# Transposing the triangular inverse with VectorE's 32x32 block transposes at levels 0 to 4 of the KDA and RWKV stages

**Profiler page.** The page is one execution under the profiler, slowest core; times in us unless marked ns, Lnnn a source line. Parts: engine busy times, 40 slices in busy tenths (PEclk is TensorE's granted clock), DMA queues, the critical chain, the costliest instruction groups (busy, mean ns, idle before and its releaser), DMA issues. The chain is left out here.

```text
span 6071.5 us, 124589 instructions
## 1 busy us (share of the span) xinstructions
PE 5377.8 (89%) x52876; PEld 3575.9 (59%) x52876; DVE 3374.1 (56%) x4652; ACT 2730.4 (45%) x5041; POOL 2237.4 (37%) x1391
## 2 busy tenths in 40 slices
PE   6888699855899689999999999998999988889999
PEld 5777466544666366767667676764444466554444
DVE  5665444444444278888888888885222166662221
ACT  3223344354444366666666656664111166661111
POOL 4554100001000067777777777774222200002222
PEclk8999799977899799999999999999999998889999
DMA  0000100000000000000000000001111100011111
GB/s 28 2 3 2 34 1 1 17 0 34 1 1 1 17 24 19 24 19 18 24 19 24 19 18 25 18 24 76 46 39 39 42 0 0 0 59 59 40 39 45
DMA packets 60472, 136.76 MB, mean 23 GB/s; under 512 B 11622, under 2 KB 23910, under 8 KB 58698
## 3 DMA queue, kind: packets, MB, share of 16 engines
q1 hardware_dynamic: 59978, 129.56, 6.4%
HBM read 127.03 MB, written 2.50 MB: 21 GB/s over the span
## 5 line engine op out<-in xcount | busy, mean ns | idle before, releaser
L607 PE MATMUL ps<-moe_xn_all,moe_w 128*128 128x512 f32 x1792 | 808.3, 594 | 1.7 <-DVE moe_h L720 1.7
L720 DVE TENSOR_TENSOR moe_h<-moe_silu,ps 128x512 f32<-128x512 f32 x224 | 153.8, 687 | 935.8 <-ACT moe_silu L662 928.7
L607 PEld LDWEIGHTS ps<-moe_xn_all,moe_w 128*128 128x128 f32 x1792 | 340.1, 191 | 424.5 <-issue 421.7
L1803 DVE SCALAR_TENSOR_TENSOR kda_cv<-kda_pre,kda_w_front,kda_cv 128x1024 f32<-128x1024 f32 x298 | 586.4, 1968 | 4.2 <-ACT kda_cv L1723 1.7
L662 ACT ACTIVATE moe_silu<-ps 128x512 f32<-128x512 f32 x224 | 133.8, 597 | 985.9 <-PE ps L607 985.9
L563 POOL TENSOR_TENSOR moe_h<-moe_h,moe_cb 128x512 f32<-128x512 f32 x176 | 233.9, 1329 | 696.1 <-DVE moe_h L720 696.1
L2006 POOL TENSOR_TENSOR kda_g<-kda_g,kda_f 128x512 f32<-128x512 f32 x225 | 478.8, 2128 | 15.0
L617 PE MATMUL ps<-moe_h,moe_w 128*128 128x512 f32 x896 | 420.4, 592 | 0.0
L1685 PE MATMUL ps<-kda_xn_all,kda_w_front 128*128 128x512 f32 x808 | 373.0, 605 | 27.0 <-DMA kda_w_front<-in_Kw 24.7
L2035 POOL TENSOR_TENSOR kda_cols<-kda_col,kda_g 128x512 f32<-128x512 f32 x192 | 381.7, 1988 | 17.1 <-POOL kda_f L2012 1.7
L2103 PE MATMUL ps<-kda_x_sb,kda_t 64*64 64x32 f32 x5120 | 310.1, 220 | 41.3 <-ACT kda_x_sb L2182 41.3
(11 more groups left out here) (503 smaller groups left out, 12326.2 us busy)
## 6 DMA issues: line engine op xcount, KB each, us to landing
kda_col<-kda_beta SPq DMA_DIRECT2D x34, 512.0 KB, 4.2
moe_w<-in_Mw SPq DMA_DIRECT2D x6, 2816.0 KB, 20.1
moe_cb<-kda_beta SPq DMA_DIRECT2D x64, 256.0 KB, 3.1
kda_w_front<-in_Kw SPq DMA_DIRECT2D x34, 455.0 KB, 4.3
moe_cb<-kda_beta SPq DMA_DIRECT2D x32, 224.0 KB, 3.0
kda_w_out<-in_Kw SPq DMA_DIRECT2D x32, 192.5 KB, 2.4
moe_cb<-kda_beta SPq DMA_DIRECT2D x32, 192.0 KB, 2.8
moe_cb<-kda_beta SPq DMA_DIRECT2D x32, 160.0 KB, 2.6
```

Source lines behind the costliest of these rows:

```text
L607: last = nc.tensor.matmul(ps_gu[u % 2][r], w13[:, k, i, r], n.xn[:, k, cols(c)], start=k == 0, stop=k == KD - 1)
L1803: ins = nc.vector.scalar_tensor_tensor(cv[i % 2][:], pre[i % 2][:, :, j:j + SEQ], w_vec(w, K_CONV + i * CONV + j), cv[i % 2][:], ALU.mult, ...
```

**Old kernel.**

| | before |
|---|---|
| time, median of 3 runs | 6084.16 us (6082.53 to 6097.18) |
| span of the profiled execution (it has no time of its own) | 6071.5 us |
| mean granted TensorE clock | 0.942 of full speed |
| KDA passes, 2430 to 3900 us: TensorE, VectorE, ScalarE, GpSimd busy | 1383.43, 1253.53, 913.93, 1125.58 of 1470 us |
| the same: granted TensorE clock | 0.99 |
| RWKV, 300 to 450 us: TensorE, VectorE, ScalarE, GpSimd busy | 129.09, 89.17, 42.49, 84.73 of 150 us |
| VectorE, 3000 to 3600 us: idle ahead of L1841, for ScalarE's inverse | 67.8 us |
| VectorE, 3000 to 3600 us: idle ahead of L2253, the masks of the scores | 14.3 us |

**Task.**

```python
# KDA (per head), one step per token
state = state * jnp.exp(g_i)[..., None]
inner = jnp.einsum('bhk,bhkv->bhv', k_i, state)
state = state + jnp.einsum('bhk,bhv->bhkv', b_i[..., None] * k_i, v_i - inner)
o_i = jnp.einsum('bhk,bhkv->bhv', q_i, state)
# RWKV-7 (per head), one step per token
sa = jnp.einsum('bhij,bhj->bhi', S, at)
S = S * wt[:, :, None, :] + sa[:, :, :, None] * bt[:, :, None, :] + vt[:, :, :, None] * kt[:, :, None, :]
yt = jnp.einsum('bhij,bhj->bhi', S, rt)
```

**Change tried.** VectorE's `transpose` turns every 32x32 block of its operand where it stands. Up to level 4, the finished blocks of T are at most 32 wide, so the turned 32x32 blocks of slot 0 are slot 1. At levels 1 to 4 (`TURNED`) the second product of `t_times_x` is dropped and the second half of `update` becomes a transpose of slot 0, which waits for the first half; X is needed in 32 of its 64 columns alone, so `lt_times_t` computes and ScalarE copies these. At level 0, slot 1 is set to the identity, the masked scores are written into it with a predicated copy, and slot 0 is its transpose; the level 0 product and the two additions go. Level 5 and the last level stay. KDA's core of the diff is below; RWKV's has the same edits.

```diff
+TURNED = range(1, B_LEVELS - 1)
...
             def lt_times_t(l):
...
                 for mt in range(MATS):
                     for b in corners:
-                        rhs = block_ident[b] if l == 0 else t[b, mt, 0]
-                        last = nc.tensor.matmul(ps_x[b, mt], lt[b, l, mt], rhs, start=True, stop=True)
+                        if l in TURNED:
+                            last = nc.tensor.matmul(ps_x[b, mt, 0:HALF // 2], lt[b, l, mt],
+                                                    own_half(t[b, mt, 0], 1 << l, 0), start=True, stop=True)
+                        else:
+                            last = nc.tensor.matmul(ps_x[b, mt], lt[b, l, mt], t[b, mt, 0], start=True, stop=True)
...
             def t_times_x(l):
...
                     for b in corners:
-                        nc.tensor.matmul(ps_dt[b, mt, 0], t[b, mt, 1], own_half(x_sb[b, mt], h, 0), start=True,
-                                         stop=True)
-                    for b in corners:
-                        last = nc.tensor.matmul(ps_dt[b, mt, 1], x_sb[b, mt], own_half(t[b, mt, 1], h, 1), start=True,
+                        last = nc.tensor.matmul(ps_dt[b, mt, 0], t[b, mt, 1], x_sb[b, mt, 0:HALF // 2], start=True,
                                                 stop=True)
+                    if l not in TURNED:
+                        for b in corners:
+                            last = nc.tensor.matmul(ps_dt[b, mt, 1], x_sb[b, mt], own_half(t[b, mt, 1], 1 << l, 1),
+                                                    start=True, stop=True)
...
             scores(0)
             f.decay()
-            lt_times_t(0)
...
             def copy_x(l, rows=slice(0, P)):
-                act.wait_ge(n.x_ready, at(n.x_ready, l + 1))
-                nc.scalar.activation(x_sb[rows], ps_x[rows], ACT.Copy).then_inc(n.x_in_sb, 1)
+                act.wait_ge(n.x_ready, at(n.x_ready, l))
+                if l in TURNED:
+                    nc.scalar.activation(x_sb[:, :, 0:HALF // 2], ps_x[:, :, 0:HALF // 2], ACT.Copy
+                                         ).then_inc(n.x_in_sb, 1)
+                else:
+                    nc.scalar.activation(x_sb[rows], ps_x[rows], ACT.Copy).then_inc(n.x_in_sb, 1)
...
                 dve.wait_ge(n.sc_ready, at(n.sc_ready, l + 1))
-                nc.vector.tensor_tensor(second(lt[:, l]), part(0), keep.to_broadcast(shape), ALU.mult
-                                        ).then_inc(n.lt_ready, 1)
+                if l == 0:
+                    dve.wait_ge(n.t_clear, at(n.t_clear, 1))
+                    nc.vector.copy_predicated(second(t[:, :, 1]), bits.to_broadcast(shape), part(0)
+                                              ).then_inc(n.lt_ready, 1)
+                else:
+                    nc.vector.tensor_tensor(second(lt[:, l]), part(0), keep.to_broadcast(shape), ALU.mult
+                                            ).then_inc(n.lt_ready, 1)
...
                     dve.wait_ge(n.t_ready, at(n.t_ready, 2 * l + r))
-                    nc.vector.tensor_tensor(own, step, own, ALU.add).then_inc(n.t_ready, 1)
+                    if r == 1 and l in TURNED:
+                        dve.wait_ge(n.t_ready, at(n.t_ready, 2 * l + 2))
+                        nc.vector.transpose(t[:, :, 1], t[:, :, 0]).then_inc(n.t_ready, 1)
+                    else:
+                        nc.vector.tensor_tensor(own, step, own, ALU.add).then_inc(n.t_ready, 1)
...
+            nc.vector.tensor_copy(t[:, :, 1], ident).then_inc(n.t_clear, 1)
             masks(0)
             dve.wait_ge(n.lt_ready, at(n.lt_ready, 1))
-            nc.vector.tensor_tensor(t[:, :, 1], lt[:, 0], ident, ALU.add).then_inc(n.t_ready, 1)
-            dve.wait_ge(n.x_ready, at(n.x_ready, 1))
-            nc.vector.tensor_tensor(t[:, :, 0], ps_x, ident, ALU.add).then_inc(n.t_ready, 2)
+            nc.vector.transpose(t[:, :, 0], t[:, :, 1]).then_inc(n.t_ready, 3)
             tail.inner(0)
```

More of the change, by code:

```diff
@@ L1625, in kda @@
         n = s.names("scaled rows_scaled g_step g_clear final_scaled first_scaled diag_ready diag_done sc_ready lt_ready sc_done x_ready "
-                    "x_in_sb dt_ready t_ready uf_ready aq_in_sb bg_ready bg_in_sb d_ready d_in_sb z_ready z_in_sb "
+                    "x_in_sb dt_ready t_ready t_clear uf_ready aq_in_sb bg_ready bg_in_sb d_ready d_in_sb z_ready z_in_sb "
                     "e1_ready e1_in_sb gate_ready gate_in_sb y_ready ysq yss_ready ylog yrs gated o_ready out_ready x_done")
@@ L1634, in kda @@
             final_scaled=3, first_scaled=2, diag_ready=1, diag_done=1, sc_ready=LEVELS, lt_ready=B_LEVELS + QT,
-            sc_done=B_LEVELS, x_ready=LEVELS, x_in_sb=B_LEVELS, dt_ready=B_LEVELS, t_ready=2 * B_LEVELS + 1,
+            sc_done=B_LEVELS, x_ready=B_LEVELS, t_clear=1, x_in_sb=B_LEVELS, dt_ready=B_LEVELS, t_ready=2 * B_LEVELS + 1,
             uf_ready=3, aq_in_sb=4, bg_ready=1, bg_in_sb=1, d_ready=2, d_in_sb=2, z_ready=1, z_in_sb=1, e1_ready=1,
@@ L2085, in lt_times_t @@
             def lt_times_t(l):
-                if l == 0 and turn.index:
+                if l == 1 and turn.index:
                     pe.wait_ge(n.bg_in_sb, at(n.bg_in_sb, 0))
                 pe.wait_ge(n.lt_ready, at(n.lt_ready, l + 1))
-                if l > 0:
-                    pe.wait_ge(n.t_ready, at(n.t_ready, max(2 * l, 3)))
+                pe.wait_ge(n.t_ready, at(n.t_ready, max(2 * l, 3)))
                 for mt in range(MATS):
                     for b in corners:
-                        rhs = block_ident[b] if l == 0 else t[b, mt, 0]
-                        last = nc.tensor.matmul(ps_x[b, mt], lt[b, l, mt], rhs, start=True, stop=True)
+                        if l in TURNED:
[3 more added lines that the diff above has]
+                            last = nc.tensor.matmul(ps_x[b, mt], lt[b, l, mt], t[b, mt, 0], start=True, stop=True)
                 last.then_inc(n.x_ready, 1)
             def t_times_x(l):
-                h = 1 << l
                 pe.wait_ge(n.x_in_sb, at(n.x_in_sb, l))
@@ L2600, in rwkv7 @@
         n = s.names("g_clear first_scaled rows_scaled cols_scaled g_step colg_ready final_ready diag_ready diag_done sc_ready "
-                    "lt_ready sc_done x_ready x_in_sb dt_ready t_ready corner_in_sb cross_in_sb uf_ready bg_ready bg_in_sb "
+                    "lt_ready sc_done x_ready x_in_sb dt_ready t_ready t_clear corner_in_sb cross_in_sb uf_ready bg_ready bg_in_sb "
                     "e0_ready e0_in_sb d0_ready d0_in_sb z_ready z_in_sb e1_ready e1_in_sb d1_ready d1_in_sb y_ready")
@@ L2762, in lt_times_t @@
             pe.wait_ge(n.lt_ready, l + 1)
-            if l > 0:
-                pe.wait_ge(n.t_ready, max(2 * l, 3))
+            pe.wait_ge(n.t_ready, max(2 * l, 3))
             for at in range(MATS):
                 for b in corners:
-                    rhs = block_ident[b] if l == 0 else t[b, at, 0]
-                    last = nc.tensor.matmul(ps_x[b, at], lt[b, l, at], rhs, start=True, stop=True)
+                    if l in TURNED:
+                        last = nc.tensor.matmul(ps_x[b, at, 0:HALF // 2], lt[b, l, at], own_half(t[b, at, 0], 1 << l, 0),
+                                                start=True, stop=True)
+                    else:
+                        last = nc.tensor.matmul(ps_x[b, at], lt[b, l, at], t[b, at, 0], start=True, stop=True)
             last.then_inc(n.x_ready, 1)
         def t_times_x(pe, l):
-            h = 1 << l
             pe.wait_ge(n.x_in_sb, l)
@@ L2776, in t_times_x @@
                 for b in corners:
[L2777 to L2780, removed]
+                    last = nc.tensor.matmul(ps_dt[b, at, 0], t[b, at, 1], x_sb[b, at, 0:HALF // 2], start=True, stop=True)
+                if l not in TURNED:
+                    for b in corners:
+                        last = nc.tensor.matmul(ps_dt[b, at, 1], x_sb[b, at], own_half(t[b, at, 1], 1 << l, 1), start=True,
+                                                stop=True)
             last.then_inc(n.dt_ready, 1)
@@ L2793, in core_pe @@
             values_pe(pe)
-            lt_times_t(pe, 0)
             bonus_pe(pe)
@@ L2946, in core_act @@
             for l in range(1, B_LEVELS):
-                act.wait_ge(n.x_ready, l + 1)
-                nc.scalar.activation(x_sb[:], ps_x, ACT.Copy).then_inc(n.x_in_sb, 1)
+                act.wait_ge(n.x_ready, l)
+                wide = HALF // 2 if l in TURNED else HALF
+                nc.scalar.activation(x_sb[:, :, 0:wide], ps_x[:, :, 0:wide], ACT.Copy).then_inc(n.x_in_sb, 1)
             act.wait_ge(n.sc_done, B_LEVELS)
@@ L2952, in core_act @@
             front.loras()
-            act.wait_ge(n.x_ready, LEVELS)
+            act.wait_ge(n.x_ready, B_LEVELS)
             nc.scalar.activation(x_sb[upper], ps_x[upper], ACT.Copy).then_inc(n.x_in_sb, 1)
@@ L3033, in masks @@
                 dve.wait_ge(n.sc_ready, l + 1)
```

(20 more changed lines are left out.)

**Predicted.** The prediction took VectorE to bind KDA's levels, with TensorE running beside it. KDA's 16 us and RWKV's 24 us won made 40 us together, giving 6044 us, range 5985 to 6100 us.

**After the run.** The kernel now needs 2.6% more time.

| | before | after |
|---|---|---|
| time, median of 4 runs | 6083.34 us (6079.0 to 6097.18) | 6245.94 us (6243.61 to 6252.99) |
| ratio, 95% interval | | 1.026 [1.0244, 1.0275] |
| time of the profiled execution / its span | - / 6071.5 us | 6244.99 / 6242.1 us |
| mean granted TensorE clock | 0.942 | 0.897 |
| to the last residual sum of RWKV | 623.5 us | 614.4 us |

The change costs 162.6 us. By stages, from the two profiled executions (170.6 us apart), KDA is 164.4 us longer, RWKV 9.1 us shorter, and the later stages, whose code is the same, 14.1 us longer. In the eight profiled kernels of this study those stages took between 1856.6 us, with 151 us of them at the lower clock, and 1883.6 us, with 212 us, so I read the 14 us as scatter of the clock.

The account below looks back on a forecast made before the run.

Parts of the forecast that it names:

- VectorE binds the levels, TensorE runs beside it, and half of its products go: KDA levels: VectorE, hardly idle, sets the pace; TensorE, 94% busy, loses some 5 us a pass without being the bound.
- VectorE gets 1.3 us more work a pass: KDA: VectorE loses 3.7 us of updates and gains 5.0 us of transposes, identity copy and dearer masked write.
- Its 1.5 us of waits a pass vanish, and 0.5 us a pass is won: KDA: VectorE's waits for scores, about 1.5 us a pass, and a little at the joints vanish, winning 16 us.
- The strongest way to the other side: transposes of 1.2 us beside GpSimd: KDA: dearer transposes give VectorE 3.3 us more a pass, kernel about 6110 us; slower overall had chance 0.18.
- RWKV gives 24 us: RWKV, 8 passes: four levels save about 0.6 us each, the missing level 0 product about 0.7 us; 3 us a pass.

**Why the prediction was wrong.**

The main cause of the 162.6 us lies in KDA, which took 164.4 us more. Its levels were held by VectorE and TensorE at once, and the change made both worse. VectorE's stream got longer, by 81 us of busy time. TensorE, with 4960 matmul records less, ran out of work, paused in every pass, and fell to 1.2 GHz for 539 instead of 55 us, so that the light work took 62 us longer than the heavy work had. Undoing one of the two alone brought nothing. With VectorE's additions back at levels 1 to 4 and TensorE's products still dropped, the stage took 2152 us. With the transposes kept and all dropped products issued again, their results unread, it took 2157 us. With additions and products both put back at levels 1 to 4, it took 2048 us, against 2148 us after the change and 1983 us before.

- *VectorE binds the levels, TensorE runs beside it, and half of its products go.* Half right. TensorE's products did not bind the stage by themselves, since it stayed as long with all of them issued again. But VectorE's work did not bind it by itself either, since the additions in place of the transposes brought nothing while TensorE's products stayed dropped. With TensorE's pauses filled by unread products, the stage took 2110 us. Of the 127 us that it still lost, 113 us were VectorE's busy time, but TensorE was busy 131 us longer too.
- *VectorE gets 1.3 us more work a pass.* For the instructions exchanged this was right: 42.6 us in 31 passes, 1.37 us, in part because two misses cancelled. The transpose was estimated at 0.8 us and took 0.71 us; the copy of the identity was put at 0.7 us and took 0.98 us. What was left out is the instructions that did not change: they grew by another 38 us, and the taps alone by 49 us where TensorE's pauses were filled.
- *Its 1.5 us of waits a pass vanish, and 0.5 us a pass is won.* This is the step that failed: KDA lost 5.3 us a pass. The wait for scores grew from 47.5 to 121.4 us in 31 passes, 1.5 to 3.9 us. The argument took TensorE's work as a span that shortens when products go, and had no term for the clock. But the products had filled the time in which TensorE would have waited for VectorE. Without them it waits 53, 42 and 40 us at three places that had under 1 us before, the clock falls after the waits, and the next scores take 1.97 instead of 1.15 us. A pair of kernels shows that this is the clock. Both issued the products of levels 1 to 4 again, unread; one issued an unread set at level 0 as well, the other did not. VectorE's busy time was the same to 5 us and TensorE's idle time to 1 us, yet the one with less work was 89 us slower in KDA, with 533 instead of 239 us at 1.2 GHz.
- *The strongest way to the other side: transposes of 1.2 us beside GpSimd.* The side was right, the mechanism not: a transpose took 0.71 us in KDA and in RWKV.
- *RWKV gives 24 us.* It gave 9 us. VectorE's wait of the update went, 14.8 to 2.5 us, as foreseen. But TensorE waited 38.9 instead of 25.5 us for the update, at a granted clock of 0.88 instead of 0.92, and the copy of the identity took 1.78 us each time.

Two things stay open. One is how much of the loss is the new level 0: with everything else put back the stage was still 65 us longer, but part of that came from the unread product in that experiment. The other is what VectorE's longer stream costs by itself: no kernel that kept the transposes held the clock up throughout; even with TensorE's work back and with its pauses filled, 239 and 147 us of the stage were at 1.2 GHz, against 55 us before.

**What to carry to other kernels.**

Where two engines are both nearly without gaps, taking work from one and giving some to the other pays only if the receiver has slack; here some 160 matmul records a pass less on TensorE bought nothing in KDA, where VectorE had hardly any idle time in the levels. Before removing matmuls from a stage whose granted clock is near 1, ask whether they fill time in which TensorE would wait: here the pauses cost more than the products had, because what followed them ran at 1.2 instead of 2.4 GHz. And when undoing one half of a change brings nothing back, undo both before dropping the theory: two bounds of nearly equal length hide each other.

**What the runs showed of the hardware.**

- Issuing fewer matmuls made a stage slower: 26980 records in 2246 us against 27972 records in 2157 us, with granted clocks of 0.88 and 0.94. Products that nothing reads bought time: with 7936 records more than after the change, KDA took 2110 instead of 2148 us.
- VectorE's transpose of 128x512 took 0.71 to 0.74 us in all 200 instances, with GpSimd at work or not. The taps, which read two operands from SBUF, took between 1.28 and 2.55 us for the same shape, by what ran beside them: in the kernel after the change, the 35 taps with no GpSimd instruction beside them took 1.28 us on average, the 224 with GpSimd busy for at least 95% of their time 2.23 us. GpSimd's own instructions of unchanged shape got shorter with the change: the widening of the decays took 1.87 us on average after, 2.14 us before. The Trainium skill, GPSIMD Engine Reference, section "8. Key points", says that GpSimd shares its SBUF interfaces with VectorE and contends with VectorE instructions that run in a 2-port mode or have two SBUF inputs; these rows fit that for the taps, and the transpose, with one input, did not stretch.
- One input does not always spare an instruction: VectorE's copy of the identity took 0.97 to 0.99 us in 31 KDA passes with GpSimd at work beside it for more than half of its time, 0.41 us in the one pass where that was a quarter, and 1.78 us in RWKV.
- That the taps grew because they now fall beside GpSimd's work is argued: where TensorE's pauses were filled, 248 of the stage's 279 taps had GpSimd busy for at least 95% of their time, before the change 217. No run took GpSimd's work away.
